# First layer's attention in pairs of half-array heads, second sequence 20 plan units behind instead of 65

## The diff under test

The 16 chains of layer 0 become 8 pairs in the form of `PAIR1`: one chain in each half of the array, q masked for all 512 tokens at once (`parts4`), and v as 32 weights. The sums come from ScalarE; the mixed result is copied out, transposed back, divided and joined once for two pairs. In both layers a transpose of 128x128 becomes two of 64x128, one for each half of the rows, written to two banks; scores use two banks in turn instead of three. The second stream follows 20 units behind.

```diff
-PAIR_LAG = 2
-BEHIND = 65.0
+MIX_AFTER = 2
+BEHIND = 20.0
...
-    parts8 = (i[:, None] // DH0 == np.arange(8)[None, :]).astype(f)
+    parts4 = (i[:, None] % 64 // DH0 == np.arange(4)[None, :]).astype(f)
...
-    def __init__(self, pairs):
-        self.pairs = pairs
+    def __init__(self, pairs, per, out, shut):
+        self.pairs, self.per, self.out, self.shut = pairs, per, out, shut
+        self.groups = pairs // per
         self.kinds = [[(3, 0)], [(2, 0), (0, 3 * P)], [(1, 0)]]
         self.cells = [(p, kind) for p in range(pairs) for kind in range(3)]
+        self.steps = len(self.cells) + shut
     def items(self, i):
...
-FULL0 = Shape(2, False, 2 * DH0)
-PAIR1 = Pairs(HEADS // 2)
+        return self.valid(i) and (i + 1) % (3 * self.per) == 0
+    def group(self, i):
+        return i // (3 * self.per)
+PAIR0 = Pairs(HEADS, 2, 2 * DH0, 3)
+PAIR1 = Pairs(HEADS // 2, 1, DH1, 2)
 LOCAL = Shape(1, True, DHW)
-ROUNDS = [FULL0, PAIR1, PAIR1, LOCAL, LOCAL]
+ROUNDS = [PAIR0, PAIR1, PAIR1, LOCAL, LOCAL]
...
+                self.kept, self.parts = (self.blank[:, 2 * i:2 * i + 2, :, :].rearrange("p s e n -> p (s e n)") for i in range(2))
+                self.inv = self.rr[:, :, :].rearrange("p u (t e s) -> p (u t) e s", e=2, s=2)
...
         def pe_pair_scores(pe, st, A, r, k):
-            pair, first = A.cells[k][0], 2 * k
-            if k >= 2:
-                pe.wait_ge(st.copied1.sem, st.copied1.at(k - 1, r))
+            pair, kind = A.cells[k]
+            tile = pair // 4 if A is PAIR0 else pair
+            to_q = 2 + pair % 2 if A is PAIR0 else pair
             if k >= 1:
                 pe.wait_ge(st.copied.sem, st.copied.at(k, r))
+            if k >= A.shut and A.last(k - A.shut):
+                pe.wait_ge(st.x_read.sem, st.x_read.at(A.group(k - A.shut) + 1, r))
+            if A is PAIR0 and kind == 0:
+                pe.wait_ge(st.blanked.sem, st.blanked.at(pair + 1, r))
             for qt, at, n in A.items(k):
                 for e in range(2):
                     half = slice(64 * e, 64 * e + 64)
-                    pe.matmul(st.bank((first + e) % 3)[:, at:at + n], st.q[half, pair, qt * P:(qt + 1) * P], st.k[half, pair, 0:n], start=True, stop=False)
+                    pe.matmul(st.bank((k + e) % 2)[:, at:at + n], st.q[half, to_q, qt * P:(qt + 1) * P], st.k[half, tile, 0:n], start=True, stop=False)
                 for h in range(2):
                     for e in range(2):
                         half, to = slice(64 * e, 64 * e + 64), at + n - P + WIN * h
-                        ins = pe.matmul(st.bank((first + e) % 3)[:, to:to + WIN], picks[h][half, :], steps[h][half, :], start=False, stop=(h == 1))
+                        ins = pe.matmul(st.bank((k + e) % 2)[:, to:to + WIN], picks[h][half, :], steps[h][half, :], start=False, stop=(h == 1))
                         if h and qt == A.items(k)[-1][0]:
                             ins.then_inc(st.scores.sem, 1)
         def pe_pair_turn(pe, st, A, r, k):
+            blocks = A.blocks(k)
+            if k >= 1:
+                pe.wait_ge(st.copied1.sem, st.copied1.at(k, r))
             for e in range(2):
                 pe.wait_ge(st.exped.sem, st.exped.at(2 * k + e + 1, r))
-                for _, at, _ in A.blocks(k):
-                    to = at + 2 * P * e if A.last(k) else at
-                    ins = pe.transpose(st.bank((2 * k + (0 if A.last(k) else e)) % 3)[:, to:to + P], st.probs[:, 2 * (k % 2) + e, at:at + P], ident[:, :])
-                if e or not A.last(k):
-                    ins.then_inc(st.turned_p.sem, 1)
-        def pe_pair_spread(pe, st, A, r, k):
-            pe.wait_ge(st.spread_done.sem, st.spread_done.at(A.cells[k][0] + 1, r))
+                for b, (_, at, _) in enumerate(blocks):
+                    to = 64 * (len(blocks) * e + b)
+                    for h in range(2):
+                        half, bank = slice(64 * h, 64 * h + 64), 2 if h else k % 2
+                        ins = pe.transpose(st.bank(bank)[:, to:to + 64], st.probs[half, 2 * (k % 2) + e, at:at + P], ident[half, half])
+                        if e and b == len(blocks) - 1:
+                            ins.then_inc(st.turned_p.sem, 1)
+        def pe_pair_back(pe, st, A, r, j):
+            g = A.group(j - A.shut)
+            if A is PAIR0:
+                pe.wait_ge(st.o_read.sem, st.o_read.at(g + 1, r))
+            else:
+                pe.wait_ge(st.spread_done.sem, st.spread_done.at(g + 1, r))
+            pe.wait_ge(st.copied.sem, st.copied.at(min(j - 1, len(A.cells)), r))
+            src = st.kept if A is PAIR0 else st.spread
             for qt in range(NT):
-                ins = pe.transpose(st.bank((2 * k + 1) % 3)[:, qt * P:(qt + 1) * P], st.spread[:, qt * P:(qt + 1) * P], ident[:, :])
-            ins.then_inc(st.turned_p.sem, 1)
+                ins = pe.transpose(st.bank(j % 2)[:, qt * P:(qt + 1) * P], src[:, qt * P:(qt + 1) * P], ident[:, :])
+            ins.then_inc(st.turned_x.sem, 1)
         def pe_pair_mix(pe, st, A, r, k):
-            pair = A.cells[k][0]
+            pair, kind = A.cells[k]
             pe.wait_ge(st.copied.sem, st.copied.at(k + 1, r))
-            if not A.last(k):
-                pe.wait_ge(st.copied1.sem, st.copied1.at(k + 1, r))
-            if pair and k % 3 == 0:
-                pe.wait_ge(st.o_ready.sem, st.o_ready.at(pair, r))
-            for qt, at, kt in A.blocks(k):
+            pe.wait_ge(st.copied1.sem, st.copied1.at(k + 1, r))
+            if A.group(k) and k % (3 * A.per) == 0:
+                pe.wait_ge(st.o_read.sem, st.o_read.at(A.group(k), r))
+            blocks = A.blocks(k)
+            for b, (qt, at, kt) in enumerate(blocks):
                 for e in range(2):
-                    part = st.turn[:, 2 * (k % 2), at + 2 * P * e:at + 2 * P * e + P] if A.last(k) else st.turn[:, 2 * (k % 2) + e, at:at + P]
-                    ins = pe.matmul(st.bank(3)[64 * e:64 * e + 64, qt * P:(qt + 1) * P], st.v1[:, kt, 2 * pair + e, 0:DH1], part, start=(kt == 0), stop=(kt == qt))
+                    to = 64 * (len(blocks) * e + b)
+                    part = st.turn[:, 2 * (k % 2):2 * (k % 2) + 2, to:to + 64]
+                    if A is PAIR0:
+                        rows, v = 64 * e + 32 * (pair % 2), st.v0[:, kt, pair // 4 * 4 + 2 * e + pair // 2 % 2, :]
+                    else:
+                        rows, v = 64 * e, st.v1[:, kt, 2 * pair + e, 0:DH1]
+                    ins = pe.matmul(st.bank(3)[rows:rows + A.out, qt * P:(qt + 1) * P], v, part, start=(kt == 0), stop=(kt == qt))
             ins.then_inc(st.mixed.sem, 1)
         def pe_pair_attention(pe, st, A, r):
-            pe.wait_ge(st.qk_ready.sem, st.qk_ready.at(8, r))
-            pe.wait_ge(st.v_ready.sem, st.v_ready.at(4, r))
-            for k in range(len(A.cells) + PAIR_LAG):
-                if k >= 2 and A.last(k - 2):
-                    pe_pair_spread(pe, st, A, r, k - 2)
-                if 0 <= k - 1 < len(A.cells):
+            for k in range(A.steps):
+                if A.valid(k - 1):
                     pe_pair_turn(pe, st, A, r, k - 1)
-                if k >= PAIR_LAG:
-                    pe_pair_mix(pe, st, A, r, k - PAIR_LAG)
-                if k < len(A.cells):
+                if A.last(k - A.shut):
+                    pe_pair_back(pe, st, A, r, k)
+                if A.valid(k - MIX_AFTER):
+                    pe_pair_mix(pe, st, A, r, k - MIX_AFTER)
+                if A.valid(k):
                     pe_pair_scores(pe, st, A, r, k)
                 yield "att"
...
+                if A is PAIR0 and A.last(c):
+                    g = A.group(c)
+                    act.wait_ge(st.mixed.sem, st.mixed.at(c + 1, r))
+                    if g:
+                        act.wait_ge(st.turned_x.sem, st.turned_x.at(g, r))
+                    act.copy(st.kept, st.bank(3)).then_inc(st.o_read.sem, 1)
...
+                    n = P * len(A.blocks(t))
+                    act.copy(st.turn[:, 2 * (t % 2), 0:n], st.bank(t % 2)[:, 0:n]).then_inc(st.copied.sem, 1)
...
+            def blank(p):
+                if p >= 2:
+                    pool.wait_ge(st.scores.sem, st.scores.at(6 * (p - 1), r))
+                pool.tensor_tensor(st.q[:, 2 + p % 2, :], st.q[:, p // 4, :], parts4[:, p % 4:p % 4 + 1].to_broadcast([P, N]), ALU.mult).then_inc(st.blanked.sem, 1)
...
+                if A.last(c):
+                    g = A.group(c)
+                    dve.wait_ge(st.turned_x.sem, st.turned_x.at(g + 1, r))
+                    if A is PAIR0:
+                        if g:
+                            dve.wait_ge(st.o_joined.sem, st.o_joined.at(g))
+                        dve.wait_ge(st.inverse.sem, st.inverse.at(2 * g + 2, r))
+                        dve.tensor_tensor(st.parts.rearrange("p (c d) -> p c d", d=A.out), st.bank(k % 2).rearrange("p (c d) -> p c d", d=A.out),
```

(116 more changed lines are left out.)

73 lines of the change are left out of this document (29 added, 44 removed).

## What the kernel has to compute

```python
# layer 0 attention, N = 512, D = 128, 8 heads, DH = 16 (per half of a head)
Q, K, V = (X @ W).reshape(b, n, H, 2 * DH).transpose(0, 2, 1, 3)      # for W_q, W_k, W_v
A1 = softmax(causal(Q[..., :DH] @ K[..., :DH].T * DH ** -0.5))
A2 = softmax(causal(Q[..., DH:] @ K[..., DH:].T * DH ** -0.5))
O = (A1 - lam[h] * A2) @ V
O = O / sqrt(mean(O * O) + EPS) * rms_scale * (1 - LAMBDA_INIT)
return O.transpose(0, 2, 1, 3).reshape(b, n, H * 2 * DH) @ W_o
```

## The kernel as it stood

| | us |
|---|---|
| median of 3 runs (lowest, highest) | 945.74 (934.5, 1019.67) |
| the profiled execution's own time | 942.08 |
| span of its slowest core | 940.3 |
| TensorE busy (matmul) | 786.0 (84%) |
| VectorE busy | 482.5 (51%) |
| ScalarE busy | 391.4 (42%) |
| GpSimd busy | 216.5 (23%) |
| chain that ended last, on TensorE | 68% of the span |

### Its profile

The page is one execution under the profiler, slowest core; times in us unless marked ns, Lnnn a source line. Parts: engine busy times, 40 slices in busy tenths (PEclk is TensorE's granted clock), DMA queues, the critical chain, the costliest instruction groups (busy, mean ns, idle before and its releaser), DMA issues.

```text
span 940.3 us, 13855 instructions; the slowest of 8 cores (919.3 to 940.3 us)
## 1 busy us (share of the span) xinstructions
PE 786.0 (84%) x5220; PEld 580.3 (62%) x5220; DVE 482.5 (51%) x1088; ACT 391.4 (42%) x908; POOL 216.5 (23%) x334
## 2 busy tenths in 40 slices
PE   2999999999997678888997787798577999957966
PEld 1687678776764446546775344597245897724964
DVE  1235334347356564555764975344788444276332
ACT  1454454344443332156661435444345546133521
POOL 0321222111132000370003520221336221033200
PEclk9999998779998798999999989899799999779996
DMA  8500000000000000000000000000000000000000
GB/s 212 206 2 1 1 1 1 0 1 1 1 1 0 1 1 1 0 1 2 1 2 1 0 1 2 1 1 2 0 0 1 2 1 1 1 0 12 1 1 11
DMA packets 5423, 11.20 MB, mean 12 GB/s; under 512 B 813, under 2 KB 3245, under 8 KB 5102
## 3 DMA queue, kind: packets, MB, share of 16 engines
q1 hardware_dynamic: 5358, 10.32, 3.8%
HBM read 9.79 MB, written 0.52 MB: 11 GB/s over the span
## 4 chain that ended last, share of the span: by engine, by line
PE 68%; DVE 17%; POOL 5%; ACT 5%; issue 3%; DMA 1%; SPq 0%; POOLq 0%; DVEq 0%; ACTq 0%
PE ps L514 13%; PE ps L487 12%; PE ps L498 6%; PE ps L539 5%; PE ps L576 5%; PE ps L553 4%; PE ps L629 4%; DVE s_turn L1224 3%; ACT s_probs L848 3%; POOL s_o L1020 2%; PE ps L615 2%; POOL s_probs L1020 2%; PE ps L599 2%; PE ps L488 2%; PE ps L786 2%
## 5 line engine op out<-in xcount | busy, mean ns | idle before, releaser
L514 PEld LDWEIGHTS ps<-s_v,s_turn 128*128 128x128 f32 x1088 | 141.6, 202 | 41.6 <-issue 28.5
L1135 DVE TENSOR_REDUCE s_nm<-ps 128x2 f32<-128x384 f32 (+4 forms) x144 | 88.3, 615 | 153.1 <-PE ps L488 153.0
L514 PE MATMUL ps<-s_v,s_turn 128*128 128x33 f32 (+1 forms) x1088 | 150.5, 283 | 13.3 <-DVE s_hT L1157 7.0
L818 ACT COPY s_turn<-ps 128x512 f32<-128x512 f32 (+1 forms) x144 | 81.0, 563 | 191.9 <-PE ps L498 191.6
L487 PE MATMUL ps<-s_k,s_blank 128*128 128x192 f32 (+4 forms) x512 | 152.3, 402 | 6.8 <-POOL s_blank L980 4.8
L980 POOL TENSOR_TENSOR s_blank<-s_q,cols 128x256 f32<-128x256 f32 x128 | 80.2, 637 | 225.7 <-PE ps L488 203.8
L831 ACT ACTIVATE s_probs<-ps,s_nm 128x192 f32<-128x192 f32 (+4 forms) x256 | 107.9, 472 | 17.9 <-DVE s_nm L1135 17.3
L487 PEld LDWEIGHTS ps<-s_k,s_blank 128*128 128x128 f32 x512 | 81.7, 199 | 21.4 <-issue 5.6
L498 PE MATMUL ps<-ident,s_probs 128*128 128x128 f32 x544 | 90.0, 287 | 0.0
L1189 DVE TENSOR_REDUCE s_nm<-ps 128x1 f32<-128x512 f32 (+3 forms) x128 | 55.2, 483 | 59.9 <-PE ps L543 59.9
L848 ACT ACTIVATE s_probs<-ps,s_nm 128x512 f32<-128x512 f32 (+3 forms) x128 | 66.3, 533 | 31.3 <-DVE s_nm L1189 31.3
(11 more groups left out here) (167 smaller groups left out, 1103.8 us busy)
## 6 DMA issues: line engine op xcount, KB each, us to landing
w1qkv<-in_w1qkv_dram SPq DMA_DIRECT2D x1, 1536.0 KB, 10.2
wqkv<-in_wqkv_dram SPq DMA_DIRECT2D x1, 1536.0 KB, 16.3
s_o<-in_wmod_dram SPq DMA_DIRECT2D x2, 384.0 KB, 5.4
gw<-in_gw_dram SPq DMA_DIRECT2D x1, 682.0 KB, 18.0
s_x<-in_x_dram SPq DMA_DIRECT2D x2, 256.0 KB, 7.7
fw<-in_fw_dram SPq DMA_DIRECT2D x2, 256.0 KB
w1out<-in_w1out_dram SPq DMA_DIRECT2D x1, 512.0 KB, 12.7
xpos<-in_xpos_dram SPq DMA_DIRECT2D x1, 512.0 KB, 16.8
```

The lines of the kernel that those rows point to most:

```text
L514: ins = pe.matmul(st.bank(3)[:, to:to + w], st.turn[:, i % TURN_SLOTS, b * P:(b + 1) * P], v[:, kt, c // A.parts, :], start=(b == 0 or blo ...
L818: act.copy(st.turn[:, t % TURN_SLOTS, 0:n], st.bank(2)[:, 0:n]).then_inc(st.copied.sem, 1)
L1135: dve.tensor_reduce(st.nm[:, col:col + m], st.bank(i % 2)[:, 0:m * n].rearrange("p (m n) -> p m n", n=n), AX.X, ALU.max, negate=True).then ...
```

## On the chip

New time over old: 1.0865, so slower.

The changed kernel takes 1013.3 us (median of 10 runs, 1009.6 to 1069.03) against 944.72 us before (median of 10). The ratio is 1.0865, with a 95% interval of 1.0794 to 1.0935: 8.7% slower, where 12% faster was forecast. The chip was disturbed in part of the runs (some cores at a lower clock than others in the same program), so whole times go by the ratio or by the range given, and stretches are read on cores whose clock was not lowered, except where the slowest core is named.

The account below looks back on a forecast made before the run. It took layer 0's attention to be bound by TensorE. Pairs -105, lone pace +20, narrower transposes -15 and shorter tail -15 sum to -115 us, giving 830 us, between 795 and 872.

Parts of the forecast that it names:

- with the streams 45 units closer that tail shrinks: -15: From 800 to 941 us, one stream mostly alone, TensorE idle for 36 us: a smaller lag was to save 15 us.
- The old attention: Layer 0's attention before the change: groups summing to 229 us in 220 us, scaled to 257 us of TensorE for both streams.
- The new price: Layer 0's attention in paired form: sixteen pairs at 9.5 us are 152 us, 105 less than 257.
- The lone pace: Ends of layer 0's attention with one stream in it: 17.8 us a pair, bound by its chain; +39 us, half taken: +20.
- The narrower transposes: Both layers' transposes in two halves side by side: up to 1.4 us a pair for 32 pairs, taken as -15 us.
- The rival named in the forecast: Two score banks serialize paired cells, and projections wait on GpSimd: about 985 us; chance of slower by over 2%: 0.03.
- Layer 0's pairs running one after the other: Layer 0's attention, two score banks: sixteen pairs at the lone 17.8 us are 285 us, 28 above 257.
- Projections of both streams colliding: Projections of both streams, side by side at the smaller lag, wait on GpSimd: 15 us lost.

## Afterwards

### Why the prediction was wrong

**The main cause is the lag, the distance of the second stream, by what it does behind the first attention.** Four kernels tell the two parts of the change apart. The three parts of the span are those up to the end of the second stream's layer 0 attention (from 31 us), of its layer 1 attention, and of the kernel, on one core each:

| | layer 0 | layer 1 | rest | sum | TensorE idle |
|---|---|---|---|---|---|
| before (lag 65, old form) | 246 | 324 | 325 | 895 | 137 |
| only the lag set to 20 | 226 | 358 | 386 | 970 | 182 |
| only the new attention, lag 65 | 318 | 345 | 325 | 988 | 230 |
| the change | 206 | 380 | 385 | 971 | 227 |

Behind the first attention the lag costs 95 us with the old form (649 to 744) and 95 us with the new one (670 to 765). At a lag of 20 these two parts hold 97 TensorE instructions more of some 3,700 to 4,000, 13 to 14 us at their mean busy time (an estimate from the same stretches); the rest is 42 to 45 us of more idle TensorE and a lower clock. The new attention adds 21 us there. Against these stand the 40 us by which the first part got shorter: 95 + 21 - 40 is the 76 us that the change lost on these cores.

In whole times, the lag alone took the kernel from 945.79 to 1003.96 us, 58 us more, and the new attention alone to 1028.04, 82 us more; both together cost 69. So the lag is not 58 of the 69 in any fixed sense: each part costs time by itself, and together they cost less than their sum, because in layer 0 the pairs gain from the small lag (318 to 206 us) as much as the rest of the kernel loses by it.

**The step that failed is "with the streams 45 units closer that tail shrinks: -15".** The tail did shrink: TensorE is idle for 21 of the last 140 us instead of 36. The step missed by pricing the lag by the tail alone. At 65 units one stream's attention, rich in matmuls, lies over the other's feed-forward part, norms and projections. At 20 units like lies over like. Where both streams project for local attention, VectorE is busy for 49 to 50 of 60 us and TensorE for 31 to 33, with the new form or with the lag alone. The last part of the kernel, of unchanged code, takes 385 or 386 us with a lag of 20 and 325 with 65, with the old form or the new.

**The clock is part of it.** From 225 to 350 us, where both streams of the changed kernel are in the feed-forward part and the projections behind it, the granted clock is 0.63 on average, so TensorE is at the lower of its two levels, 1.2 GHz (0.5), for most of the time. Before that, in the shared attention, it was at 1.00 with TensorE 91% busy (63.80 of 70 us). 256 useless matmuls in that part raised the clock to 0.89 and shortened that third of the kernel from 380 to 363 us, while the parts without them kept their 206 and 385 us. The Trainium skill, TensorE: Matmul & The Clock Gate, section "HAM oscillation — how this bites in real kernels", says that waits between bursts of matmuls send the array back to half rate and that each following burst then starts cold. By that page these gaps cost more than their own length, and the trace with the filler agrees.

**The old attention was priced too high.** This is the second step that failed, and it carried the most weight: 105 us were to be saved. The forecast summed four rows of groups to 229 us in a stretch of 220 us and scaled it to 257. Rows of matmuls overlap in the pipe, so their busy times don't add. The whole engine was busy for 211.34 us of that stretch, projections and feed-forward work included (slowest core of the kernel before):

```profile
60.00:280.00 220.00, 211.34 (x1315) 162.12 (x1315) 100.58 (x217) 98.68 (x193) 45.87 (x74) 0.93 0.00 1
```

A sum of parts that is longer than the stretch should have stopped it. With the lag at 20, the old form took 226 us from 31 us to the end of both attentions, with TensorE busy for 206, and the new one 206 us with 156 busy. So the pairs saved 50 us of TensorE and not 105, and 30 of the 50 came back as idle time (50 us instead of 20).

**The new price held.** Pairs in layer 0 at 9.5 us each were forecast, and 8.3 us were measured with both streams in them.

**The lone pace was right in kind and too small.** It was forecast at +20 us. At a lag of 65, where each stream has layer 0 nearly to itself, pairs made that part 72 us longer (318 against 246 us), with TensorE idle for 98 us instead of 18. Taking VectorE's maximum over 8 keys only, with TensorE's work unchanged, made it 31 us shorter, 18 of them idle time and 13 by a higher granted clock (0.85 against 0.79). The old form kept several cells between scores and mix and so was bound by TensorE, while a pair's next scores wait for the copy of its last probabilities. At a lag of 20 the same loss is the 30 us of idle time above.

**The narrower transposes were to give 15 us, and the new form of layer 1 that holds them cost some 20.** In halves they take 2.2 us a pair instead of 2.9, half of the saving that was hoped for. The Trainium skill, TensorE: Matmul & The Clock Gate, section "Part 3: Packing small matmuls — row/col tiling", says that small matmuls on different tiles of the array, such as different groups of rows, run at the same time. This trace agrees in direction: 8 transposes of 64 columns take 0.46 us where 4 of 128 took 0.66. But each bank now holds a half of both heads' probabilities, so ScalarE's copy waits for the transposes of both. From the timelines of the two slowest cores, first the kernel before in layer 1, then the changed kernel in layer 0 (start, length, instruction, idle time and releaser):

```profile
332.34 0.37 ACT L848 ACTIVATE s_probs<-ps,s_nm 128x128 f32<-128x128 f32 x1
332.59 0.21 ACT L848 ACTIVATION_READ_ACCUMULATOR s_probs<-ps,s_nm 128x1 f32 x1
332.68 0.60 ACT L855 COPY s_turn<-ps 128x512 f32<-128x512 f32 x1
```

```profile
110.96 0.21 ACT L889 ACTIVATION_READ_ACCUMULATOR s_probs<-ps,s_nm 128x1 f32 x1
...
111.22 0.46 PE L576 MATMUL ps<-ident,s_probs 64*128 64x64 f32 x8 [0.20 <-ACT s_probs L889]
...
111.72 0.58 ACT L900 COPY s_turn<-ps 128x512 f32<-128x512 f32 x1 [0.55 <-PE ps L576]
```

In this cell of the kernel before, the copy follows the second exponential at once; in this one of the changed kernel, 0.55 us of waiting lie between. Single cells mislead, though. Over the whole of layer 1's part at a lag of 65, the copy with the new form (core of 1018.9 us), and with layer 1's old form put back (core of 993.4 us):

```profile
L900 ACT COPY s_turn<-ps 128x512 f32<-128x512 f32 (+1 forms) x48 | 24.7, 515 | 43.5 <-PE ps L576 43.5
```

```profile
L959 ACT COPY s_turn<-ps 128x512 f32<-128x512 f32 x48 | 28.3, 589 | 36.4 <-PE ps L642 36.0
```

The wait is 0.91 us a copy against 0.76, 7 us more in all, and the copies themselves take 4 us less. So this wait is a small part of what the new form costs: with layer 1's old form back at a lag of 65, layer 1's part took 325 us instead of 345, with TensorE idle for 56 us instead of 69 and busy for 269 instead of 276, at a clock of 0.94 instead of 0.88. Transposes in halves, two banks for the scores and the copies came together, and which of them makes the 20 us was not tried apart. On cores of a like clock, 0.87, the difference was 11 us. At a lag of 20 the old form cut idle time by 15 us, but the whole kernel took 1038.56 us, and that stays open.

**The sum.** On one core of each, before 926 us; the lag alone +75, where -15 was forecast; the new attention on top of it -20 in layer 0, where -105 and +20 were forecast, +22 in layer 1, where the narrower transposes were to help both layers by 15, and -1 after: 1002. Taken the other way round, the new attention first is +93 and the lag then -17. That is near the forecast's -15 for the lag by luck: it is 112 us less in layer 0's part and 95 us more behind it. The rival named in the forecast, a slower kernel of about 985 us, had two parts. Layer 0's pairs running one after the other, 28 us slower than the old form, did not happen at a lag of 20, where they are 20 us faster. Projections of both streams colliding had the right place; its price there was 15 us, and the engine that fills is VectorE rather than GpSimd (48.95 against 27.59 of 60 us).

### What to carry to other kernels

The distance between two interleaved streams is a choice of what lies over what. Before it is changed, list for each stretch which engine each stream wants, and price the whole length, not the end where one is alone. Don't add the busy times of overlapping groups: check the sum against the engine's busy time in the same stretch. A form that saves TensorE work but lengthens the chain of a step pays only where another stream fills the gaps. When two changes go in together, try each alone: here both cost time alone, and neither number alone gives their sum.

### What was not expected of the hardware

More work made a part shorter: 256 bf16 matmuls of 192 columns, 24.7 us of busy time, took the granted clock from 0.63 to 0.89 over 125 us and 17 us off that third of the kernel; the whole kernel's median did not show it. Cores that run the same program were granted different clocks and spread with them: with the paired form in layer 0, the old one in layer 1 and a lag of 65, eight cores ran from 993.4 us at a clock of 0.887 to 1029.3 us at 0.830.
